# Attention scores from float32r parts on the two row halves of TensorE, row maxima over two banks

## The edit

The split of q and k has two parts, high and low, in float32r instead of three in bf16, and a stack has 48 rows of float32r instead of 96 of bf16. Two heads stand in one stack tile, one from partition 0, one from partition 64, and their matmuls follow each other on the two row halves of the array, into two banks. Row maxima are reduced over both banks by one VectorE instruction for each block; a wave of maxima holds two banks and one or two blocks. The maximum rows have two parts instead of three. The mask product is split into halves of 64 rows. The ones of the stacks come from a GpSimd memset of the whole tile instead of a load. The tasks part1 and left1 are gone, and MAX_COUNTS counts waves instead of banks.

```diff
-PARTS = 3
-STACK = 6 * DH
-STACK_DMAS = 3 + 6
+PARTS = 2
+PAIRS = QH // 2
+TILE = P // 2
+STACK = 3 * DH
+STACK_DMAS = 2 * 2 * 2
 MROWS = STACK + PARTS
 MASKED = -1e30
-ONES_BF16_PAIR = 0x3F803F80
...
-MAX_BANKS = []
-for _i in range(BLK):
-    _c0 = min(_i + 1, 4) * P
-    _n = min(QH, HALF // _c0)
-    MAX_BANKS += [(_i, 0, 0, _c0, list(range(a, a + _n))) for a in range(0, QH, _n)]
-    if _i >= 4:
-        _c1 = (_i - 3) * P
-        _n = min(QH, HALF // _c1)
-        MAX_BANKS += [(_i, 1, HALF, _c1, list(range(a, a + _n))) for a in range(0, QH, _n)]
-NMAX = len(MAX_BANKS)
-NMAX0 = sum(1 for bank in MAX_BANKS if bank[0] < HBLK)
-ALL_MAX = NMAX * QUADS * B
-PIECES = [(0, (0,), NMAX0), (0, (1,), NMAX)] + [(q, (0, 1), (q + 1) * NMAX) for q in range(1, QUADS * B)]
+def width_of(block, chunk):
+    return (min(block + 1, HBLK) if chunk == 0 else block + 1 - HBLK) * P
+FIRST_WAVES = [[(2, 0), (0, 0)], [(1, 0)], [(3, 0)], [(5, 0)], [(5, 1)], [(6, 1), (4, 1)], [(4, 0)], [(6, 0)], [(7, 0)], [(7, 1)]]
+OTHER_WAVES = [[(2, 0), (0, 0)], [(1, 0), (5, 1)], [(3, 0)], [(6, 1), (4, 1)], [(4, 0)], [(5, 0)], [(6, 0)], [(7, 0)], [(7, 1)]]
+WAVES = []
+for _q in range(QUADS * B):
+    _list = FIRST_WAVES if _q == 0 else OTHER_WAVES
+    if _q == 0:
+        WAVES += [(_q, _pair, _w) for _w in _list[:3] for _pair in range(PAIRS)] + [(_q, _pair, _w) for _w in _list[3:] for _pair in range(PAIRS)]
+    else:
+        WAVES += [(_q, _pair, _w) for _w in _list for _pair in range(PAIRS)]
+ALL_MAX = len(WAVES)
+QUAD_END = [max(n for n, w in enumerate(WAVES) if w[0] == q) + 1 for q in range(QUADS * B)]
+QUAD_START = [min(n for n, w in enumerate(WAVES) if w[0] == q) for q in range(QUADS * B)]
+NMAX0 = 3 * PAIRS
...
-        for a in range(2):
-            yield "score", 0, a
-            if banks:
-                yield "MAX", 0, banks.pop(0)
+        yield "score", 0, 0
+        if banks:
+            yield "MAX", 0, banks.pop(0)
...
+        size = 2 if kind == "MAX" else 1
+        if size == 2:
+            at += at % 2
+        if at + size > ring:
+            at = 0
+        found.append(tuple(range(at, at + size)))
+        at = (at + size) % ring
+    return found
...
-        parts = [sb(f"parts{n}", [P, PARTS, 2, HALF], bf16) for n in range(2)]
-        qs = [sb(f"qs{g}", [MROWS, QH, T], bf16) for g in range(QUADS)]
-        ks = [sb(f"ks{g}", [MROWS, QH, T], bf16) for g in range(QUADS)]
+        high = [sb(f"high{n}", [P, 2, HALF], f32r) for n in range(2)]
+        qs = [sb(f"qs{g}", [P, PAIRS, T], f32r) for g in range(QUADS)]
+        ks = [sb(f"ks{g}", [P, PAIRS, T], f32r) for g in range(QUADS)]
...
-        exp_ps = [ctx.enter_context(nc.psum_tensor(f"exp_ps{n}", [P, HALF], f32)) for n in range(EXP_RING)]
-        max_ps = [ctx.enter_context(nc.psum_tensor(f"max_ps{n}", [P, HALF], f32)) for n in range(MAX_RING)]
+        banks = ctx.enter_context(nc.psum_tensor("banks", [P, PRO_RING, HALF], f32))
         pv_ps = ctx.enter_context(nc.psum_tensor("pv_ps", [P, HALF], f32))
-        misc = ctx.enter_context(nc.psum_tensor("misc", [P, HALF], f32))
...
+            ops.tensor_tensor(rots[n][:, 2:4, :], rots[n][:, 0:2, :], high[n][:, :, :].bitcast(f32), ALU.subtract).then_inc(rot_steps[n], 1)
...
-                q_src, k_src = (parts_dram[b][hg, qk, h0:h0 + QH] for qk in range(2))
-                first_row = [sum(PARTS - m for m in range(n)) * DH for n in range(PARTS)]
-                for part in range(PARTS):
-                    for u in ((2 * hg, 2 * hg + 1) if half is None else (2 * hg + half,)):
-                        wait_part(sp, b * UNITS + u, part)
-                    for copy in range(PARTS - part):
-                        row = first_row[part] + copy * DH
-                        sp.dma_start(ks[g][row:row + DH, :, cols], k_src[:, part, :, cols].rearrange("h r t -> r h t")).then_inc(stack_landed[g], 16)
-                    row = first_row[PARTS - 1 - part]
-                    sp.dma_start(qs[g][row:row + (part + 1) * DH, :, cols], q_src[:, 0:part + 1, :, cols].rearrange("h p r t -> (p r) h t")).then_inc(stack_landed[g], 16)
+                if b == 0 and half != 1:
+                    sp.wait_ge(ones_ready, g + 1)
+                for u in ((2 * hg, 2 * hg + 1) if half is None else (2 * hg + half,)):
+                    wait_parts(sp, b * UNITS + u)
+                for t in range(2):
+                    q_src, k_src = (parts_dram[b][hg, qk, h0 + t:h0 + QH:2, :, :, cols].rearrange("h p r t -> (p r) h t") for qk in range(2))
+                    row = t * TILE
+                    sp.dma_start(ks[g][row:row + 2 * DH, :, cols].bitcast(f32), k_src).then_inc(stack_landed[g], 16)
+                    sp.dma_start(qs[g][row + DH:row + 3 * DH, :, cols].bitcast(f32), q_src).then_inc(stack_landed[g], 16)
+                    sp.dma_start(ks[g][row + 2 * DH:row + 3 * DH, :, cols].bitcast(f32), k_src[0:DH]).then_inc(stack_landed[g], 16)
+                    sp.dma_start(qs[g][row:row + DH, :, cols].bitcast(f32), q_src[0:DH]).then_inc(stack_landed[g], 16)
...
-                q, m = divmod(n, NMAX)
-                b, g = divmod(q, QUADS)
-                i, _, key0, w, heads = MAX_BANKS[m]
-                if m == 0 or n == NMAX0:
+                q, pair, blocks = WAVES[n]
+                g = q % QUADS
+                if n == QUAD_START[q] or n == NMAX0:
                     pe.wait_ge(stack_landed[g], stack_landed_at(q, n == 0))
-                bank = free_bank("MAX", 0, n)
-                diag = key0 + w == (i + 1) * P
-                for k, h in enumerate(heads):
-                    last = nc.tensor.matmul(bank[:, k * w:(k + 1) * w], qs[g][0:STACK, h, i * P:(i + 1) * P], ks[g][0:STACK, h, key0:key0 + w], start=True, stop=not diag)
+                free_bank("MAX", 0, n)
+                at = 0
+                for i, c in blocks:
+                    w, key0 = width_of(i, c), c * HALF
+                    diag = key0 + w == (i + 1) * P
+                    for t in range(2):
+                        rows = slice(t * TILE, t * TILE + STACK)
+                        last = nc.tensor.matmul(banks[:, PLACE[OPERATION["MAX", 0, n]][t], at:at + w], qs[g][rows, pair, i * P:(i + 1) * P],
+                                                ks[g][rows, pair, key0:key0 + w], start=True, stop=not diag)
                     if diag:
-                        last = nc.tensor.matmul(bank[:, (k + 1) * w - P:(k + 1) * w], identb[:], maskb[:], start=False, stop=True)
+                        for m in range(2):
+                            for t in range(2):
+                                rows = slice(t * TILE, (t + 1) * TILE)
+                                last = nc.tensor.matmul(banks[:, PLACE[OPERATION["MAX", 0, n]][t], at + w - P + m * TILE:at + w], identb[rows, m, :],
+                                                        maskb[rows, 0:P - m * TILE], start=False, stop=m == 1)
+                    at += w
...
-                for at, h, jj, f in todo:
+                    todo = [(pair * 2 * P, pair, j, 2 * P) for pair in range(PAIRS)]
+                for n, (at, pair, jj, f) in enumerate(todo):
                     w = HALF - f
-                    last = nc.tensor.matmul(ps[:, at:at + w], ks[g][0:MROWS, h, jj * P:(jj + 1) * P], qs[g][0:MROWS, h, t0 + f:t0 + HALF], start=True, stop=True)
-                last.then_inc(scored, 1)
+                    for t in range(2):
+                        if n == 0:
+                            wait_exp_bank(2 * s + t)
+                        rows = slice(t * TILE, t * TILE + MROWS)
+                        last = nc.tensor.matmul(banks[:, EXP_BANK[2 * s + t], at:at + w], ks[g][rows, pair, jj * P:(jj + 1) * P],
+                                                qs[g][rows, pair, t0 + f:t0 + HALF], start=True, stop=True)
+                        if n == len(todo) - 1:
+                            last.then_inc(scored, 1)
...
-                nc.vector.tensor_reduce(pmax[:, heads[0]:heads[-1] + 1, i, c], bank_of(OPERATION["MAX", 0, n])[:, 0:len(heads) * w].rearrange("p (h w) -> p h w", w=w),
-                                        AX, ALU.max).then_inc(max_reduced, 1)
-                for p, (pq, halves, banks) in enumerate(PIECES):
-                    if pq == q and banks == n + 1:
+                first, at = PLACE[OPERATION["MAX", 0, n]][0], 0
+                for i, c in blocks:
+                    w = width_of(i, c)
+                    last = nc.vector.tensor_reduce(pmax[:, pair:QH:PAIRS, i, c], banks[:, first:first + 2, at:at + w], AX, ALU.max)
+                    at += w
+                last.then_inc(max_reduced, 1)
...
-                dve.wait_ge(piece_steps, p * 2 + 1)
-                nc.vector.scalar_tensor_tensor(left, peak, -1.0, rows[:, 0, :], ALU.mult, ALU.subtract).then_inc(drained["dve"], 1)
-                wait_drained(dve, "MT", b, p)
-                nc.vector.tensor_copy(rows[:, 1, :], left).then_inc(piece_steps, 1)
-                dve.wait_ge(piece_steps, p * 2 + 2)
```

(78 more changed lines are left out.)

149 lines of the change are left out of this document (74 added, 75 removed), and 36 rows, old and new, of tables (MAX_COUNTS, PROLOGUE, SLOT_TASKS).

## The computation

```python
def attn(xn, w_qkv, b_qkv, w_out, b_out):       # B 16, T 1024, D 256, H 16 heads, Dh 16
    qkv = xn @ w_qkv.T + b_qkv
    q, k, v = split_heads(qkv)
    q, k = rope(q, k)
    scores = jnp.einsum('bhtd,bhsd->bhts', q, k) / jnp.sqrt(jnp.float32(Dh))
    scores = jnp.where(causal, scores, -jnp.inf)
    out = jnp.einsum('bhts,bhsd->bhtd', jax.nn.softmax(scores), v)
    return out.transpose(0, 2, 1, 3).reshape(b, t, d) @ w_out.T + b_out

def ffn(xn, ...):                               # base product + gated LoRA of rank 8, 8 experts
    gating = softmax(xn @ router_w.T + router_b).astype(bfloat16)
    return xn @ base_w.T + base_b + 2 * einsum('bsr,erd,bse->bsd', xn @ lora_A, lora_B, gating)

x + attn(layernorm(x), ...) + ffn(layernorm(x), ...)
```

## Where the time went without the edit

| | |
|---|---|
| timed runs, us | 377.13, 387.61, 386.84; median 386.84 |
| profiled execution: span of the slowest core, us | 377.8 (cores 369.9 to 377.8) |
| TensorE busy, weight loads busy | 339.8 us (90%), 170.8 us (45%) |
| VectorE busy | 270.3 us (72%) |
| ScalarE busy | 192.5 us (51%) |
| GpSimd busy | 132.8 us (35%) |
| chain of waits by engine | TensorE 64%, DMA 12%, VectorE 11%, SyncE's queue 6% |

### Profiler output for the unedited kernel

One profiled execution on the slowest core, in us unless ns is written; L12 is line 12 of the kernel. 1 busy time (PEld: TensorE's weight loads), 2 busy tenths in 40 slices (PEclk: granted clock), 3 DMA queues, 4 the chain that ended last, 5 costly groups with the idle time before them and its releaser, 6 DMA issues.

```text
span 377.8 us, 6414 instructions; the slowest of 8 cores (369.9 to 377.8 us)
## 1 busy us (share of the span) xinstructions
PE 339.8 (90%) x2207; PEld 170.8 (45%) x2207; DVE 270.3 (72%) x506; ACT 192.5 (51%) x376; POOL 132.8 (35%) x256
## 2 busy tenths in 40 slices
PE   4995779788948999999997998879999999999997
PEld 4464333336526454544432434322655544454364
DVE  4794898998845878977995897656787789642213
ACT  2131114372315774755674885564364577657940
POOL 4220344585021463576256622301340033144130
PEclk9886858998997999999998999996999999999999
DMA  7976235022290065041751093886501100210103
GB/s 187 287 189 163 64 60 109 7 80 50 56 148 16 3 111 93 25 143 29 111 89 30 14 151 81 216 121 128 107 10 44 44 4 10 78 33 8 39 0 114
DMA packets 25320, 30.72 MB, mean 81 GB/s; under 512 B 4580, under 2 KB 17212, under 8 KB 25276
## 3 DMA queue, kind: packets, MB, share of 16 engines
q1 hardware_dynamic: 25288, 30.31, 37.0%
HBM read 19.65 MB, written 8.50 MB: 75 GB/s over the span
## 4 chain that ended last, share of the span: by engine, by line
PE 64%; DMA 12%; DVE 11%; SPq 6%; issue 3%; POOL 2%; ACT 1%; ACTq 0%; DVEq 0%
PE pv_ps L802 15%; PE exp_ps L777 13%; PE max_ps L744 9%; PE max_ps L675 5%; DVE pmax L1078 5%; DMA rsum_dram<-su_inv 4%; DMA qs<-parts_dram 4%; PE misc L744 3%; PE max_ps L719 3%; SPq L544 3%; PE max_ps L706 2%; PE max_ps L746 2%; PE max_ps L682 2%; DMA sc<-rsum_dram 1%; DVE rot L1023 1%
## 5 line engine op out<-in xcount | busy, mean ns | idle before, releaser
L956 ACT ACTIVATE pt<-exp_ps 128x512 f32<-128x512 f32 x276 | 149.8, 598 | 96.8 <-PE exp_ps L777 96.0
L1078 DVE TENSOR_REDUCE pmax<-max_ps 128x1 f32<-128x512 f32 (+3 forms) x218 | 134.1, 652 | 35.3 <-PE max_ps L746 26.8
L777 PE MATMUL exp_ps<-qs,ks 99*128 99x512 bf16 (+3 forms) x368 | 101.1, 335 | 2.9 <-DMA qs<-mrow 1.7
L1228 POOL TENSOR_SCALAR_AFFINE_SELECT pt<-pt 128x256 f32<-128x256 f32 (+1 forms) x160 | 57.7, 367 | 124.1 <-ACT pt L956 120.7
L744 PE MATMUL max_ps<-ks,qs 96*128 96x512 bf16 (+3 forms) x277 | 85.8, 345 | 16.7 <-DMA qs<-parts_dram 12.6
L802 PE MATMUL pv_ps<-pt,v_aug 128*17 128x512 f32 (+3 forms) x768 | 79.7, 502 | 3.2 <-POOL pt L1228 2.6
L777 PEld LDWEIGHTS exp_ps<-qs,ks 99*128 99x128 bf16 x368 | 32.9, 100 | 47.8 <-ACT pt L956 18.2
L1078 DVE TENSOR_REDUCE pmax<-misc 128x1 f32<-128x512 f32 (+3 forms) x75 | 49.0, 653 | 5.7 <-PE misc L744 4.3
L744 PEld LDWEIGHTS max_ps<-ks,qs 96*128 96x128 bf16 x277 | 28.0, 102 | 53.0 <-issue 14.9
L746 PE MATMUL max_ps<-maskb,identb 128*128 128x128 bf16 x185 | 37.5, 229 | 0.0
L802 PEld LDWEIGHTS pv_ps<-pt,v_aug 128*17 128x17 f32 x768 | 15.6, 96 | 33.5 <-issue 24.4
(11 more groups left out here) (151 smaller groups left out, 355.2 us busy)
## 6 DMA issues: line engine op xcount, KB each, us to landing
parts_dram<-parts SPq DMA_DIRECT2D x24, 256.0 KB, 3.1
ks<-parts_dram SPq DMA_DIRECT2D x42, 128.0 KB, 4.7
qs<-parts_dram SPq DMA_DIRECT2D x7, 384.0 KB, 9.1
x<-x_in_dram SPq DMA_DIRECT2D x8, 256.0 KB, 9.1
qs<-parts_dram SPq DMA_DIRECT2D x7, 256.0 KB, 6.4
oc<-oev SPq DMA_DIRECT2D x56, 32.0 KB, 2.1
sc<-rsum_dram SPq DMA_DIRECT2D x14, 128.0 KB
out_dram<-x SPq DMA_DIRECT2D x6, 256.0 KB, 2.3
```

What stands on the lines that cost most here:

```text
L777: last = nc.tensor.matmul(ps[:, at:at + w], ks[g][0:MROWS, h, jj * P:(jj + 1) * P], qs[g][0:MROWS, h, t0 + f:t0 + HALF], start=True, stop= ...
L956: nc.scalar.activation(pt[n % PT_RING][:], all_banks[EXP_BANK[n]][:], ACT.Exp, scale=SCORE_SCALE).then_inc(exped, 1)
L1078: nc.vector.tensor_reduce(pmax[:, heads[0]:heads[-1] + 1, i, c], bank_of(OPERATION["MAX", 0, n])[:, 0:len(heads) * w].rearrange("p (h w) - ...
L1228: nc.gpsimd.affine_select(out=blocks, in_=blocks, compare_op=ALU.is_ge, fill=0.0, base=0, pattern=[[0, n], [1, P]], channel_multiplier=-1) ...
```

## Timing with the edit

Slower: a run takes 4.6% more time than it did.

The changed kernel took 393.96, 395.40, 395.16 and 391.62 us, median 394.56; the kernel before took 377.13 and 376.80 us. The changed kernel is slower: ratio 1.0457, 95% interval 1.0387 to 1.0528. The forecast was 350 us, between 330 and 376.

The account below looks back on a forecast made before the run. The prediction took the kernel to be held mostly by TensorE's fixed order, in turn with VectorE's row maxima. Its terms summed as 377 - 28 + 1, near 350 us, range 330 to 376.

Parts of the forecast that it names:

- Two heads at once, at the pace of bf16: Score and maxima matmuls on TensorE: two heads run at once on the two row halves, float32r at bf16's pace.
- The way to the slow side: Float32r at half pace or no row-half overlap, longer weight loads, late start, two-bank waits: about 388 us; chance of slower 0.13.
- About 60 us of issue time go: TensorE's scores and maxima, 124 us in all at 0.22 us per 512 columns, lose about 60 us through pairing.
- The stage can end 25 to 35 us sooner, at the share VectorE had in its best stretches: From 80 to 320 us: VectorE's work falls from about 187 to 173 us, so the stage ends 25 to 35 us sooner.
- The start: Four GpSimd memsets ahead of the first rstd delay 5 us; the removed second cast and left-over step give about 4 back.
- The end: End stage: TensorE (about 1.9 us) and ScalarE (about 2.0 us) are near balance, so only 2 to 4 us are saved.

## Looking back

### Why the prediction was wrong

**Main cause.** The change cut TensorE's columns, and the saved columns did not become time. Each of the 144 steps of the fixed order, here called slots, makes two banks of scores. From slot 18 to slot 66, at full clock, the columns fell on core 2 from 86.8 us of 97.2 to 65.5 us of 100.7, yet the time that passes beyond the columns of scores and maxima grew from 3.5 to 26.0 us; the median of the cores went from 98.0 to 100.7 us. And in stretches with less to do the emptier TensorE was granted half its clock, for 78 us a core instead of 31; in two such windows of core 0 it was 93 and 98% busy. The last exponentials came 15.6 us later: 4.7 us to the first exponential, 3.8 and 6.0 us in two places (slots 6 to 12 and 66 to 78) that ran almost wholly at full clock before and stood at half clock for 13 to 20 and 7 to 24 us after, 2.7 us in slots 18 to 66, and 1.6 us less in all the rest.

**Two heads at once, at the pace of bf16: right.** The two matmuls of a pair start 3 ns apart, and where nothing is waited for pairs follow pairs as soon as 0.23 to 0.24 us later, where each single bf16 matmul took 0.22. The way to the slow side that the prediction named had several parts, 388 us in all. Half pace or no overlap of the row halves did not happen; longer weight loads, a late start and waits that come with two banks at once did, though each was seen as an addition to half pace and not as enough by itself. The Trainium skill, TensorE: Matmul & The Clock Gate, Part 3, "The mechanism", has tiles on different rows starting within about 4 ns; the trace agrees.

**"About 60 us of issue time go": mis-sized.** It was worked out from columns alone. (At the 0.22 us that it used, scores and maxima are 63 us each and not 62, which changes nothing.) A float32r pair that follows other work cost 0.34 us to the next pair and 0.43 us to a product with v, against 0.24 and 0.33 us when the same words were read as bf16, and there are hardly any long runs of pairs. Its weight loads take 0.18 us against 0.10 of bf16. With bf16 reads alone the kernel took 379 us, so float32r's share is about 15 us, part of it by way of the clock. The Trainium skill, TensorE: Matmul & The Clock Gate, Part 2, "Weight-path perf modes", says that fast weight load is for weights that are not FP32; the load times of float32r here fit that. But even with bf16 reads the kernel was no faster than before, so this term alone does not turn the forecast.

**"The stage can end 25 to 35 us sooner, at the share VectorE had in its best stretches": the step that failed.** It took VectorE's busy share (34.1 of 40 us) as what would bind once TensorE was relieved, and let the stage shrink until that share came back. Slots 0 to 120 took 11.0 us more instead (270.1 us before, 281.1 after). VectorE's work did fall (270.3 to 247.7 us), and so did its share, to 29.6 of 40 us: nothing moved up to it. Before, TensorE's columns filled 89% of the middle, and VectorE and ScalarE had their waits inside that. After, the columns fill 65%, and three kinds of loss stand between them: weight loads of float32r that nothing hides, waits for VectorE (a wave of maxima holds two of the four banks, so that the projections behind it wait about 0.9 us instead of none) and waits for ScalarE. On cores at full clock slots 18 to 66 took 100.7 us in the changed kernel, 96.1 with reductions over half of their columns, 98.9 with exponentials over half of theirs, 93.6 with both, 95.8 with bf16 reads and 88.7 with all three (one core). The savings of 4.6, 1.8 and 4.9 us add up to 11.3, and together they gave 12.0: each loss has its own time, and no single engine's share is what binds. Shorter reductions alone brought the whole kernel back to 377 to 381 us, near the time before the change.

**The clock: no term in the sum.** Before, core 0 ran at full clock from 77 to 97 and from 225 to 245 us; after, at about the same slots (81 to 102 and 235 to 255 us), it ran at 0.5, 93 and 98% busy. Issuing the products of the maxima twice in those parts brought the clock back to 1.0 in both windows and took 4.2 and 2.8 us off the slots there (6 to 12 and 66 to 78), for a kernel that did more and ended at the same time; the 2.8 us were lost again right behind. Reading the products with v as bf16, 46 us of columns less, brought the mean clock down from 0.90 to 0.76 and left the time where it was. In both directions the clock followed TensorE's load. The Trainium skill, same page, Part 1, "What's actually happening", says that the clock is set by how busy the array has been lately, throttled by default; these two runs agree. It is not the whole picture: with shorter reductions, or shorter reductions and exponentials, the same columns came in less time, and still some cores stood at half clock for up to 20 us of slots 18 to 66, where no core of the changed kernel did. Why is open.

**The start: half right.** Four memsets ahead of the first inverse deviation were to cost 5 us and a shorter split to give 4 back. The delay was there (first inverse deviation at 11.17 us instead of 5.44), the 4 us back were not: the first exponential came 4.7 us later. A core also stood at half clock for 17 us before it, against 11 before the change, which no run separates. But the memsets are not shown to cost the kernel anything: with them moved behind the first four inverse deviations, the first exponential came 2.5 and 4.0 us sooner on the two cores that can be compared, and the last ones 1.0 us later and 1.6 us sooner.

**The end: mis-sized.** 2 to 4 us were to be saved; from slot 120 to 143 it took 29.0 us before and 28.9 after, though TensorE's columns there fell from 24.9 to 19.8 us. ScalarE's exponentials, mostly one every 0.5 us, are the limit there as soon as TensorE is not, which the prediction had as near balance; halving them gave only 1.8 us, since then TensorE's turn comes.

**What stays open.** Of the 22.5 us that scores and maxima lost beyond their columns in the middle, 14.3 went with the three edits; with all three the stretch still took 88.7 us while its columns need 65.5. The rest is not explained. The halved reductions and exponentials also take away work that the kernel before had, so they show what holds the stretch, not what the change added to it. The fixed order of the slots was made for single banks; another order, or another division of the eight banks between exponentials and maxima, was not tried.

### What to carry to other kernels

Where TensorE fills nine tenths of a stretch by its columns, count what a cheaper matmul costs from start to next start in the place where it stands: behind other work, with its weight load and the step to the next kind, not in a run of its own kind. Do not let a stage shrink to the next engine's best busy share: in a fixed order with few banks several losses each kept their own time here (2, 5 and 5 us, together 12), and no engine was full. And look at the granted clock in every stretch, core by core: before counting on slack, since a kernel that takes work off TensorE may get it back as half clock, as here with 46 us of columns less and no time won; and before comparing two kernels, since the medians alone, 98.4, 99.0 and 98.3 us for two edits and their sum, looked as if the second saving were nothing, while at full clock the stretches took 96.1, 98.9 and 93.6 us.

### What was not expected of the hardware

- A float32r pair of 512 columns behind other work takes 0.10 us longer to its successor than the same words read as bf16 with a step of two (0.34 against 0.24 us); between pairs that follow each other without a wait 0.23 to 0.24 us is seen with both.
- TensorE at half clock stayed there although it was 93 to 98% busy for 20 us, and in the kernel with cheap products with v for stretches of 75 us, 90% busy. A high busy share in a window at 0.5 was no sign here that the clock would return.
- With 46 us at half clock instead of 78, the kernel with doubled products of the maxima took the same time as the changed one, although it did more.
